# First combine stage of a macaron transformer block: the normalization of rows on ScalarE, its scale and bias on GpSimd, VectorE's steps written out

## Chip, core and metric

One NeuronCore of a Trainium2 chip runs the whole program. The metric is the device time of one execution in microseconds (us), as the median of several runs. Engines: TensorE (PE; PEld are its weight loads), VectorE (DVE), ScalarE (ACT), GpSimd (POOL), and SyncE (SP), which only issues DMAs here.

## What is computed

The reference applies a mixture-of-experts feed-forward layer, an attention layer and the same feed-forward layer again to 16 sequences of 512 tokens with 128 features, each with a residual:

```python
x = L0_attn_x                                   # (16, 512, 128) float32
x = x + 0.5 * _L0_ffn_ref(_layernorm(x), ...)   # 8 experts, top 2, plus a shared one
x = x + _L0_attn_ref(_layernorm(x), ...)        # 16 heads of 8, relative positions
x = x + 0.5 * _L0_ffn_ref(_layernorm(x), ...)

def _layernorm(x, axis=-1, eps=1e-05):
    m = jnp.mean(x, axis=axis, keepdims=True)
    v = jnp.var(x, axis=axis, keepdims=True)
    return (x - m) / jnp.sqrt(v + eps)
```

The change lies where the first feed-forward layer ends and attention begins: the experts' results are added to `x`, each row of 128 features is normalized by the second `_layernorm`, and q, k and v are computed from it by three 128x128 matrices.

## The kernel before

`build` runs `ffn` (dispatch, experts, combine), `attention`, and `ffn` again, one block after the other; each block ends with all engines at a common point. The first `combine` (`last` is False, tiles named `f1c_...`) is the stage of this case. It works on 16 batches (`NB`), one sequence each, of four tiles (`JT`) of 128 rows. For a batch b:

- SyncE loads the experts' outputs `Y` (L994), two batches ahead.
- VectorE adds them to the residual `XR` with the two gates, 8 operations (L1045), takes statistics of the four tiles (L1062) and aggregates them to mean and variance `mv` (L1070).
- GpSimd adds eps (L1030) and raises to the power -1/2, which gives `rs`, a scale for each row (L1032).
- VectorE computes `xn` = (x - mean) * rs, four operations (L1056).
- TensorE transposes the four tiles into `psT` (L1102), ScalarE copies them out as `xT` (L1085), TensorE multiplies by wq, wk and wv (L1106), and ScalarE evacuates q, k and v from `psQ`, each with its bias (L1092). V goes to `Vf`.
- VectorE transposes `Vf` in blocks of 32 (L1067) and SyncE stores the record `rc` (L1009).

Each engine has its own program, made of steps s by its function `emit`, and works on several batches in a step: in VectorE's step s, batch s-1 is combined, `xn` is made for batch s-2, and `Vf` of batch s-3 is transposed, in the order L1045, L1056, L1062, L1067, L1070. ScalarE's and TensorE's steps work on batch s-2 alone. An engine runs its instructions in the order written; semaphores (`s_rs`, `s_C`, `s_tp`, `s_mm`, `s_f` and others) hold it until another engine has come far enough. `xn` has two buffers, `rs` and `mv` four, `psT`, `xT` and each of the three `psQ` one.

`run_steps` writes out the first and the last steps and puts those between into a hardware loop of four steps per lap. In the loop the batch number is a register, so that addresses in `XR`, the gates and the values waited for are computed on the engine. VectorE's loop holds steps 8 to 15, that is the combining of batches 7 to 14.

Of the kernel before, what the change touches and what calls it, by code (L numbers as in the profile page):

```python
# [12 lines left out]
ALU = mybir.AluOpType  # L13
ACT = mybir.ActivationFunctionType
AX = mybir.AxisListType.X

P = 128
# [4 lines left out]
JT = L // P  # L22
NB = NT // JT
# [44 lines left out]
def wait(eng, *pairs):  # L68

    pairs = [(s, v) for s, v in pairs if not (isinstance(v, int) and v <= 0)]  # L70
    for _, v in pairs:
        if not isinstance(v, int):
            eng.compute_val(v)  # L73
    for s, v in pairs:
        eng.wait_ge(s, v)  # L75
# [31 lines left out]
def run_steps(eng, first, last, loop_from, loop_to, emit, u=4):  # L107

    for s in range(first, loop_from):
        emit(Step(s // u, s % u, u))  # L110
    with eng.Fori(loop_from // u, loop_to // u) as i:  # L111
        for r in range(u):
            emit(Step(i, r, u))
    for s in range(loop_to, last):
        emit(Step(s // u, s % u, u))
# [16 lines left out]
def flat(ap):  # L132
    return ap.rearrange("p a b -> p (a b)")
# [45 lines left out]
def ffn(K, tag, last):  # L179

    nc, sb = K["nc"], K["sb"]
    with ExitStack() as c:
        R = dict(
            DD=sb(c, tag + "_pdiff", [P, NT]),
            G1=sb(c, tag + "_gate1", [P, NT]),
            G2=sb(c, tag + "_gate2", [P, NT]),
            run=sb(c, tag + "_fill", [P, E]),
            tab=sb(c, tag + "_tiletab", [1, 2, ET], I32),
            Wh=sb(c, tag + "_Wgu_hi", [P, E * 2 * FF], F32R),
            Wl=sb(c, tag + "_Wgu_lo", [P, E * 2 * FF], F32R),  # L190
            Wd=sb(c, tag + "_Wd", [P, E * FC, P]),
        )
        dispatch(K, tag, R, last)
        experts(K, tag, R)
        combine(K, tag, R, last)
# [759 lines left out]
def combine(K, tag, R, last):  # L955

    nc, T, sb, ps, XR, ident, mhalf, eps, yd, rec = (
        K[k] for k in ("nc", "T", "sb", "ps", "XR", "ident", "mhalf", "eps", "yd", "rec"))
    G1, G2 = R["G1"], R["G2"]
    tag = tag + "c"  # L960
    with ExitStack() as c:
# [5 lines left out]
        KC, KA = 2 * JT, 2 * JT  # L967
        if not last:
            s_A, s_rs, s_C, s_tp, s_xT, s_mm, s_f, s_r, s_bk = (
                S(x) for x in ("stats", "rstd", "normed", "transp", "xT", "qkv", "qkvf", "rec", "scaled"))  # L970
            wq, wk, wv, bq, bk, bv = (K[k] for k in ("wq", "wk", "wv", "bq", "bk", "bv"))
            bks = sb(c, tag + "_bks", [P, 1])
            st = sb(c, tag + "_stats", [P, JT, 6])
            mv = [sb(c, f"{tag}_mv{q}", [P, JT, 2]) for q in range(4)]
            ve = sb(c, tag + "_ve", [P, JT])
            rs = [sb(c, f"{tag}_rs{q}", [P, JT]) for q in range(4)]
            xn = [sb(c, f"{tag}_xn{q}", [P, JT, D]) for q in range(2)]
            xT = sb(c, tag + "_xT", [P, L])
            Vf = [sb(c, f"{tag}_Vf{q}", [P, L]) for q in range(2)]
            rc = [sb(c, f"{tag}_rec{q}", [P, REC]) for q in range(4)]  # L980
            psT = ps(c, tag + "_psT", [P, L])
            psQ = [ps(c, f"{tag}_psQ{q}", [P, L]) for q in range(3)]
# [38 lines left out]
        @block.gpsimd  # L1021
        def _(pool):
            if last:
                return

            def emit(s):
                if s.on(-1, NB):
                    q = s.slot(-1)
                    wait(pool, (s_A, KA * s.n()))
                    nc.gpsimd.tensor_tensor(ve[:], mv[q][:, :, 1], eps[:], ALU.add).then_inc(s_rs, 1)  # L1030
                    wait(pool, (s_rs, 2 * s.n(-1) + 1), (s_C, JT * s.n(-3)))
                    nc.gpsimd.tensor_tensor(rs[q][:], ve[:], mhalf[:], ALU.pow).then_inc(s_rs, 1)  # L1032
            run_steps(pool, 0, NB + 1, 4, NB, emit)

        @block.vector
        def _(dve):
            def emit(s):
                if s.on(-1, NB):
                    q = s.slot(-1)
                    wait(dve, (s_ga[q], 16 * TOPK * (s.lap(-1) + 1)))  # L1040
                    for k, gate in ((0, G1), (1, G2)):
                        for j in range(JT):
                            t = JT * s.n(-1) + j
                            x = XR[:, bass.ds(t, 1), :].rearrange("p o d -> p (o d)")
                            nc.vector.scalar_tensor_tensor(out=x, in0=Y[q][:, k, j, :], scalar=gate[:, bass.ds(t, 1)],  # L1045
                                                           in1=x, op0=ALU.mult, op1=ALU.add).then_inc(s_cb, 1)
                        wait(dve, (s_cb, KC * s.n(-1) + JT * (k + 1)))
                if last:
                    return
                if s.on(-1, NB):  # L1050
                    wait(dve, (s_A, KA * s.n(-1)))
                if s.on(-2, NB):
                    q = s.slot(-2)
                    wait(dve, (s_rs, 2 * s.n(-1)), (s_tp, s.n(-3)))
                    for j in range(JT):
                        nc.vector.tensor_scalar(xn[s.slot(-2, 2)][:, j, :],  # L1056
                                                flat(XR[:, bass.ds(JT * s.n(-2) + j, 1), :]),
                                                mv[q][:, j, 0:1], rs[q][:, j:j + 1], ALU.subtract, ALU.mult
                                                ).then_inc(s_C, 1)
                if s.on(-1, NB):  # L1060
                    for j in range(JT):
                        nc.vector.bn_stats(st[:, j, :], flat(XR[:, bass.ds(JT * s.n(-1) + j, 1), :])).then_inc(s_A, 1)  # L1062
                    wait(dve, (s_A, KA * s.n(-1) + JT))
                if s.on(-3, NB):
                    q, q2 = s.slot(-3), s.slot(-3, 2)
                    wait(dve, (s_f, 3 * s.n(-2)), (s_st[q], 16 * s.lap(-3)))
                    nc.vector.transpose(rc[q][:, 2 * L:3 * L], Vf[q2][:]).then_inc(s_r, 1)  # L1067
                if s.on(-1, NB):
                    for j in range(JT):
                        nc.vector.bn_aggr(mv[s.slot(-1)][:, j, :], st[:, j, :]).then_inc(s_A, 1)  # L1070
            run_steps(dve, 0, NB + 3, 8, NB, emit)

        if last:
            return

        @block.scalar
        def _(act):
            nc.scalar.activation(bks[:], bk[:], ACT.Copy, scale=isq).then_inc(s_bk, 1)
            act.wait_ge(s_bk, 1)

            def emit(s):
                if s.on(-2, NB):
                    q2 = s.slot(-2, 2)
                    wait(act, (s_tp, s.n(-1)), (s_mm, 3 * s.n(-2)))
                    nc.scalar.activation(xT[:], psT[:], ACT.Copy).then_inc(s_xT, 1)  # L1085
                    q = s.slot(-2)
                    wait(act, (s_r, s.n(-3)), (s_st[q], 16 * s.lap(-2)))
                    r = rc[q]
                    for n, (dst, bias, scale) in enumerate(((r[:, 0:L], bq, 1.0), (r[:, L:2 * L], bks, isq),
                                                            (Vf[q2][:], bv, 1.0))):  # L1090
                        wait(act, (s_mm, 3 * s.n(-2) + n + 1))
                        nc.scalar.activation(dst, psQ[n][:], ACT.Identity, bias=bias[:], scale=scale  # L1092
                                             ).then_inc(s_f, 1)
            run_steps(act, 0, NB + 2, 4, NB, emit)

        @block.tensor
# [290 lines left out]
```

## Time and profile before

| | |
|---|---|
| median of 3 timed runs | 2361.47 us (2360.95 to 2361.75) |
| the profiled execution | 2359.22 us, span of its trace 2357.1 us |
| busy share: TensorE, VectorE | 89%, 81% |
| busy share: ScalarE, GpSimd | 53%, 46% |
| granted TensorE clock over the span | 0.942 of full speed |

The span is cut by the page into 40 slices of 58.9 us; the stage lies in slices 8 and 9, counted from 0. The busy shares are means over stages of very different kinds: most of the span is attention, where TensorE and VectorE are both near 100%, and they say little on a stage of 100 us. Such a stage is read from the timelines, engine by engine: which of them has no idle time in a step, and for whom the others wait.

### The profile page before, as it was taken

To read this page: it belongs to the slowest core of one execution; us is meant where nothing else is said; L and a number is where in the kernel's file an instruction comes from. 1 tells how busy PE (TensorE), PEld (TensorE's weight loads), DVE (VectorE), ACT (ScalarE), POOL (GpSimd) and SP (SyncE) were. 2 spreads that over 40 slices of the span, in tenths; PEclk is the share of its full clock that TensorE was granted. 3 is DMA by queue.
4 is the path that set the end of the run, shared out by engine and by line. 5 is a ranking of instruction groups with operands and counts; after the bars stand their busy time and mean duration, and the time that the engine had idled before them with its cause. 6 is when DMAs were issued, how large, how long until landed. Compare 5 with 4: busy or idle time off the path is not lost. (4 is left out here: it accounts for less than half of the span.)

```text
span 2357.1 us, 64584 instructions
## 1 busy us (share of the span) xinstructions
PE 2092.9 (89%) x23200; PEld 1274.9 (54%) x23201; DVE 1911.4 (81%) x3636; ACT 1258.8 (53%) x2992; POOL 1084.8 (46%) x1890
## 2 busy tenths in 40 slices
PE   7944999946999999999999999999998897499990
PEld 5634999922344444444444444444444564499990
DVE  6843666667999999999999999999998677366666
ACT  3423555524666666666666666666665233355550
POOL 4774666522343344344333443343432477466650
PEclk7977999978999999999999999999999799799995
DMA  5242222157310111011101111021000234222217
GB/s 157 74 103 64 72 71 72 54 171 224 63 26 13 38 37 37 2 38 38 37 18 22 38 37 32 7 55 38 7 6 8 92 102 100 64 72 71 72 54 220
DMA packets 171223, 147.72 MB, mean 63 GB/s; under 512 B 52002, under 2 KB 145826, under 8 KB 170722
## 3 DMA queue, kind: packets, MB, share of 16 engines
q1 hardware_dynamic: 149504, 107.26, 17.8%
q0 software_dynamic: 17280, 35.56, 4.8%
q8 instruction: 161, 2.64, 0.5%
q10 hardware_dynamic: 4194, 1.58, 0.4%
q14 instruction: 84, 0.69, 0.1%
HBM read 83.86 MB, written 60.45 MB: 61 GB/s over the span
## 5 line engine op out<-in xcount | busy, mean ns | idle before, releaser
L1242 PE MATMUL ps_scores<-c_relw,stat_rel 64*64 64x512 f32 x4096 | 958.1, 600 | 0.0
L1323 ACT ACTIVATE probs<-ps_scores,neg_max 128x512 f32<-128x512 f32 x1024 | 695.2, 683 | 434.6 <-DVE neg_max L1296 433.4
L1277 DVE STREAM_TRANSPOSE probs_T<-probs 128x1024 f32<-128x1024 f32 x512 | 628.7, 1228 | 4.9 <-ACT probs L1323 4.8
L1296 DVE TENSOR_REDUCE neg_max<-ps_scores 128x2 f32<-128x1024 f32 x512 | 615.0, 1201 | 20.3 <-PE ps_scores L1242 13.2
L1230 PE MATMUL ps_scores<-keys,stat_keys 64*64 64x512 f32 x2560 | 599.9, 598 | 4.6 <-ACT probs L1323 4.6
L1242 PEld LDWEIGHTS ps_scores<-c_relw,stat_rel 64*64 64x64 f32 x4096 | 288.2, 132 | 259.4 <-issue 197.3
L1230 PE MATMUL ps_scores<-c_KT,stat_keys 64*64 64x512 f32 x1536 | 362.7, 603 | 11.5 <-POOL stat_rel L1186 6.3
L1184 POOL TENSOR_TENSOR stat_keys<-queries_by_head,c_mask 128x128 f32<-128x128 f32 x320 | 152.4, 476 | 460.8 <-PE ps_scores L1242 460.8
L1207 PEld LDWEIGHTS ps_values<-probs_T,values_diag 128*32 128x32 f32 x8192 | 209.5, 110 | 208.5 <-issue 204.5
L1207 PE MATMUL ps_values<-probs_T,values_diag 128*32 128x128 f32 x8192 | 277.6, 277 | 3.5 <-DVE probs_T L1277 3.5
L1230 PEld LDWEIGHTS ps_scores<-keys,stat_keys 64*64 64x64 f32 x2560 | 164.2, 131 | 141.9 <-issue 130.3
L1184 POOL TENSOR_TENSOR stat_keys<-c_QA,c_mask 128x128 f32<-128x128 f32 x192 | 91.4, 476 | 282.7 <-PE ps_scores L1242 272.0
L1323 ACT ACTIVATION_READ_ACCUMULATOR probs<-ps_scores,neg_max 128x1 f32 x1024 | 200.9, 196 | 0.0
L822 POOL DMA_INDIRECT expert_out<-f2x_Ys,f2x_to x142 | 144.3, 1016 | 56.8 <-issue 54.8
L822 POOL DMA_INDIRECT expert_out<-f1x_Ys,f1x_to x142 | 142.6, 1004 | 56.6 <-issue 54.6
L341 POOL DMA_INDIRECT dispatched<-f2d_n,f2d_idx x128 | 123.5, 965 | 68.3 <-issue 40.5
L1230 PEld LDWEIGHTS ps_scores<-c_KT,stat_keys 64*64 64x64 f32 x1536 | 99.6, 132 | 99.5 <-issue 91.3
L341 POOL DMA_INDIRECT dispatched<-f1d_n,f1d_idx x128 | 124.8, 975 | 55.6 <-issue 41.7
L1186 POOL TENSOR_TENSOR stat_rel<-queries_by_row,c_mask 128x128 f32<-128x128 f32 x320 | 137.2, 429 | 0.0
L851 PE MATMUL f1x_psGU<-f1x_Xh,f1x_Th 128*128 128x256 f32 x426 | 126.9, 298 | 0.4 <-DVE f1x_Xl L905 0.4
L851 PE MATMUL f2x_psGU<-f2x_Xh,f2x_Th 128*128 128x256 f32 x426 | 126.6, 297 | 0.2 <-DVE f2x_Xl L905 0.2
L852 PE MATMUL f1x_psGU<-f1x_Xl,f1x_Th 128*128 128x256 f32 x426 | 120.9, 284 | 0.0
(268 smaller groups left out, 3595.2 us busy)
## 6 DMA issues: line engine op xcount, KB each, us to landing
qkv_record<-f1c_rec SPq DMA_DIRECT2D x16, 768.0 KB, 3.8
f1x_Xs<-dispatched SPq DMA_DIRECT2D x71, 129.0 KB
f2x_Xs<-dispatched SPq DMA_DIRECT2D x71, 129.0 KB
f1c_Y<-expert_out SPq DMA_DIRECT2D x32, 256.0 KB, 4.0
f2c_Y<-expert_out SPq DMA_DIRECT2D x32, 256.0 KB, 4.3
keys<-qkv_record SPq DMA_DIRECT2D x20, 256.0 KB
attn_out_T<-attn_out SPq DMA_DIRECT2D x16, 256.0 KB, 2.0
c_Os<-attn_out_T SPq DMA_DIRECT2D x16, 256.0 KB, 3.7
```

The source lines that it names most:

```text
L341: pool.indirect_dma_start(xd, bass.IndirectOffsetOnAxis(idx[:, k, t:t + 1], 0), n0[k][s % NR][:, j, :], None).then_inc(s_sc[s % 4], 16)
L822: pool.indirect_dma_start(yd, bass.IndirectOffsetOnAxis(to[q8][:, g:g + 1], 0), Ys[q8][:, g, :], None).then_inc(s_st[q], 16)
L851: nc.tensor.matmul(dst, wh, Xh[q][:], start=True, stop=False)
L852: nc.tensor.matmul(dst, wh, Xl[q][:], start=False, stop=False)
L1184: nc.gpsimd.tensor_tensor(SK[u % NS][:], qk, mk, ALU.mult).then_inc(s_ex, 1)
L1186: nc.gpsimd.tensor_tensor(SR[u % NS][:], qr, mr, ALU.mult).then_inc(s_ex, 1)
L1207: nc.tensor.matmul(psV[G % 2][32 * hh:32 * hh + 32, 0, :, :].rearrange("p t a -> p (t a)"), w[:, hh, r, :, :].rearrange("p k d -> p (k d)" ...
L1230: m = nc.tensor.matmul(out, SK[n // 2 % NS][p, h, :, :].rearrange("p h a -> p (h a)"), KT[q][p, h, :], start=True, stop=False)
L1242: m = nc.tensor.matmul(out, SR[n // 2 % NS][p, h, :, :].rearrange("p h a -> p (h a)"), R[p, w0:w0 + L], start=False, stop=True)
L1277: nc.vector.transpose(PT[G % 2][:, :, 2 * pair:2 * pair + 2, :, :].rearrange("p r i h a -> p r (i h a)"), Pr[U % NPAIR][:].rearrange("p i ...
L1296: nc.vector.reduce_max(nmx[U % NPAIR][:], psS[U % NPAIR][:], AX, negate=True).then_inc(s_mx, 1)
L1323: nc.scalar.activation(Pr[s][:, n % 2, :], psS[s][:, n % 2, :], ACT.Exp, bias=nmx[s][:, n % 2:n % 2 + 1], accum_out=rs[:, G % 2, tt:tt + 1 ...
```

## The change

ScalarE now makes `xn`, as Identity(scale * x + bias), where scale is `rs` and bias is `sh` = -mean * rs, both a value for each row. GpSimd gets two operations more per batch: `nm` = -mean, and `sh` = nm * rs. VectorE's four operations at L1056 are gone, and its steps in this stage are all written out, with no loop. ScalarE's new operations stand at the end of its step s and are for batch s-1; in the loop their addresses in `XR` come from a register.

```diff
+            nm = sb(c, tag + "_nm", [P, JT])
+            sh = [sb(c, f"{tag}_sh{q}", [P, JT]) for q in range(4)]
+            KN = 4
...
@@ gpsimd, emit(s)
-                    wait(pool, (s_A, KA * s.n()))
+                    wait(pool, (s_A, KA * s.n()), (s_rs, KN * s.n(-1)))
                     nc.gpsimd.tensor_tensor(ve[:], mv[q][:, :, 1], eps[:], ALU.add).then_inc(s_rs, 1)
-                    wait(pool, (s_rs, 2 * s.n(-1) + 1), (s_C, JT * s.n(-3)))
+                    nc.gpsimd.tensor_scalar(nm[:], mv[q][:, :, 0], -1.0, None, ALU.mult).then_inc(s_rs, 1)
+                    wait(pool, (s_rs, KN * s.n(-1) + 2), (s_C, JT * s.n(-4)))
                     nc.gpsimd.tensor_tensor(rs[q][:], ve[:], mhalf[:], ALU.pow).then_inc(s_rs, 1)
+                    wait(pool, (s_rs, KN * s.n(-1) + 3))
+                    nc.gpsimd.tensor_tensor(sh[q][:], nm[:], rs[q][:], ALU.mult).then_inc(s_rs, 1)
@@ vector, emit(s)
-                if s.on(-2, NB):
-                    q = s.slot(-2)
-                    wait(dve, (s_rs, 2 * s.n(-1)), (s_tp, s.n(-3)))
-                    for j in range(JT):
-                        nc.vector.tensor_scalar(xn[s.slot(-2, 2)][:, j, :],
-                                                flat(XR[:, bass.ds(JT * s.n(-2) + j, 1), :]),
-                                                mv[q][:, j, 0:1], rs[q][:, j:j + 1], ALU.subtract, ALU.mult
-                                                ).then_inc(s_C, 1)
...
-            run_steps(dve, 0, NB + 3, 8, NB, emit)
+            if last:
+                run_steps(dve, 0, NB + 3, 8, NB, emit)
+            else:
+                for n in range(NB + 3):
+                    emit(Step(n // 4, n % 4))
@@ scalar, emit(s), behind the three evacuations of batch s-2
+                if s.on(-1, NB):
+                    q = s.slot(-1)
+                    wait(act, (s_rs, KN * s.n()), (s_tp, s.n(-2)))
+                    for j in range(JT):
+                        nc.scalar.activation(xn[s.slot(-1, 2)][:, j, :], flat(XR[:, bass.ds(JT * s.n(-1) + j, 1), :]),
+                                             ACT.Identity, bias=sh[q][:, j:j + 1], scale=rs[q][:, j:j + 1]).then_inc(s_C, 1)
```

ScalarE's program in the first steps of the stage, before: the copy of `xT` and three evacuations of a batch, then the copy of the next.

```order
L1085 ACTIVATE f1c_xT<-f1c_psT 128x512
L1092 ACTIVATE f1c_rec<-f1c_psQ,c_bq 128x512
L1092 ACTIVATE f1c_rec<-f1c_psQ,f1c_bks 128x512
L1092 ACTIVATE f1c_Vf<-f1c_psQ,c_bv 128x512
L1085 ACTIVATE f1c_xT<-f1c_psT 128x512
```

The same place now:

```order
L1100 ACTIVATE f1c_xn<-residual,f1c_sh,f1c_rs 128x128 x4
L1087 ACTIVATE f1c_xT<-f1c_psT 128x512
L1094 ACTIVATE f1c_rec<-f1c_psQ,c_bq 128x512
L1094 ACTIVATE f1c_rec<-f1c_psQ,f1c_bks 128x512
L1094 ACTIVATE f1c_Vf<-f1c_psQ,c_bv 128x512
L1100 ACTIVATE f1c_xn<-residual,f1c_sh,f1c_rs 128x128 x4
L1087 ACTIVATE f1c_xT<-f1c_psT 128x512
```

The four `xn` of a batch stand between V of the batch before and `xT` of their own batch. VectorE's program in its loop, before, from the normalization on (REGISTER_ALU are instructions on registers; `c_bq`, `c_bv` above are the biases of q and v):

```order
L73 REGISTER_ALU x2
L1056 TENSOR_SCALAR f1c_xn<-residual,f1c_mv,f1c_rs 128x128 x4
L1062 BN_STATS f1c_stats<-residual 128x6 x4
L73 REGISTER_ALU
L1067 STREAM_TRANSPOSE f1c_rec<-f1c_Vf 128x512
L1070 BN_AGGR f1c_mv<-f1c_stats 128x2 x4
```

And one step of it now:

```order
L1051 SCALAR_TENSOR_TENSOR residual<-f1c_Y,f_gate,residual 128x128 x8
L1060 BN_STATS f1c_stats<-residual 128x6 x4
L1065 STREAM_TRANSPOSE f1c_rec<-f1c_Vf 128x512
L1068 BN_AGGR f1c_mv<-f1c_stats 128x2 x4
L1051 SCALAR_TENSOR_TENSOR residual<-f1c_Y,f_gate,residual 128x128 x8
```

The four `xn` and all register instructions are gone from it.

## Rows read from the trace of the kernel before

**Rows 1.** The page's slices: TensorE busy tenths, and its granted clock in tenths.
```profile
PE   7944999946999999999999999999998897499990
...
PEclk7977999978999999999999999999999799799995
```

**Rows 2.** ScalarE's timeline (start, duration, instruction, [idle before]): first and last `Vf`.
```profile
501.56 0.69 ACT L1092 ACTIVATE f1c_Vf<-f1c_psQ,c_bv 128x512 f32<-128x512 f32 x1 [1.02 <-PE f1c_psQ L1106]
...
582.02 0.69 ACT L1092 ACTIVATE f1c_Vf<-f1c_psQ,c_bv 128x512 f32<-128x512 f32 x1 [0.17 <-PE f1c_psQ L1106]
```

**Rows 3.** VectorE's timeline of one unrolled step.
```profile
508.38 2.28 DVE L1045 SCALAR_TENSOR_TENSOR residual<-f1c_Y,f_gate,residual 128x128 f32<-128x128 f32 x8
510.70 1.11 DVE L1056 TENSOR_SCALAR f1c_xn<-residual,f1c_mv,f1c_rs 128x128 f32<-128x128 f32 x4
511.73 0.87 DVE L1062 BATCH_NORM_STATS2 f1c_stats<-residual 128x6 f32<-128x128 f32 x4
512.62 0.71 DVE L1067 STREAM_TRANSPOSE f1c_rec<-f1c_Vf 128x512 f32<-128x512 f32 x1
513.26 0.34 DVE L1070 BATCH_NORM_AGGREGATE f1c_mv<-f1c_stats 128x2 f32<-128x6 f32 x4
```

**Rows 4.** ScalarE's timeline of the same step, and the next xT.
```profile
507.43 0.60 ACT L1085 ACTIVATE f1c_xT<-f1c_psT 128x512 f32<-128x512 f32 x1 [0.81 <-PE f1c_psT L1102]
509.24 0.69 ACT L1092 ACTIVATE f1c_rec<-f1c_psQ,c_bq 128x512 f32<-128x512 f32 x1 [1.22 <-PE f1c_psQ L1106]
...
510.96 0.69 ACT L1092 ACTIVATE f1c_Vf<-f1c_psQ,c_bv 128x512 f32<-128x512 f32 x1 [0.17 <-PE f1c_psQ L1106]
512.56 0.60 ACT L1085 ACTIVATE f1c_xT<-f1c_psT 128x512 f32<-128x512 f32 x1 [0.91 <-PE f1c_psT L1102]
```

**Rows 5.** TensorE's timeline, the transposes between them.
```profile
511.87 0.66 PE L1102 MATMUL f1c_psT<-ident,f1c_xn 128*128 128x128 f32 x4 [0.94 <-DVE f1c_xn L1056]
```

**Rows 6.** VectorE's timeline, `xn` in a looped step.
```profile
538.80 1.12 DVE L1056 TENSOR_SCALAR f1c_xn<-residual,f1c_mv,f1c_rs 128x128 f32 x4 [0.55 <-DVE residual L1045]
```

**Rows 7.** TensorE's timeline, the transposes of a looped step.
```profile
528.50 0.66 PE L1102 MATMUL f1c_psT<-ident,f1c_xn 128*128 128x128 f32 x4 [1.50 <-DVE f1c_xn L1056]
```

**Rows 8.** The end of the stage: ScalarE's timeline, then TensorE's.
```profile
574.19 0.60 ACT L1085 ACTIVATE f1c_xT<-f1c_psT 128x512 f32<-128x512 f32 x1 [1.01 <-PE f1c_psT L1102]
...
578.49 0.60 ACT L1085 ACTIVATE f1c_xT<-f1c_psT 128x512 f32<-128x512 f32 x1
...
577.80 0.66 PE L1102 MATMUL f1c_psT<-ident,f1c_xn 128*128 128x128 f32 x4
```

**Rows 9.** ScalarE's groups by form (busy us, mean ns); its timeline in dispatch.
```profile
L872 ACT ACTIVATE f2x_Xf<-f2x_psX,beta_col,gamma_col 128x256 f32<-128x256 f32 x71 | 40.0, 564 | 2.6 <-PE f2x_psX L834 2.6
...
L1313 ACT ACTIVATE recip_out<-ps_values 128x128 f32<-128x128 f32 x64 | 17.1, 267 | 6.8 <-PE ps_values L1214 6.8
...
L624 ACT ACTIVATE f2d_nT<-f2d_psT,beta_col,gamma_col 128x512 f32<-128x512 f32 x16 | 11.7, 773 | 37.1 <-PE f2d_psT L675 37.1
...
L632 ACT ACTIVATE f1d_n<-f1d_n 128x512 f32<-128x512 f32 x16 | 9.1, 613 | 0.0
...
51.76 1.45 ACT L624 ACTIVATE f1d_nT<-f1d_psT,beta_col,gamma_col 128x512 f32<-128x512 f32 x2 [2.36 <-PE f1d_psT L675]
```

**Rows 10.** GpSimd's timeline of one batch.
```profile
508.54 0.21 POOL L1030 TENSOR_TENSOR f1c_ve<-f1c_mv,eps 128x4 f32<-128x4 f32 x1 [3.83 <-DVE f1c_mv L1070]
508.83 1.01 POOL L1032 TENSOR_TENSOR f1c_rs<-f1c_ve,minus_half 128x4 f32<-128x4 f32 x1
```

**Rows 11.** Windows: length, busy us of each engine, granted clock (PEclk), DMA share, GB/s.
```profile
502.25:582.71 80.46, 57.66 (x147) 24.05 (x146) 68.20 (x283) 39.43 (x60) 17.07 (x28) 0.92 0.76 235
519.35:522.75 3.40, 3.40 (x6) 1.17 (x5) 3.33 (x14) 1.37 (x2) 0.76 (x1) 0.51 0.95 303
```

**Rows 12.** ScalarE's timeline in the second of these windows.
```profile
519.55 0.69 ACT L1092 ACTIVATE f1c_rec<-f1c_psQ,c_bq 128x512 f32<-128x512 f32 x1 [1.26 <-PE f1c_psQ L1106]
...
522.92 0.69 ACT L1092 ACTIVATE f1c_Vf<-f1c_psQ,c_bv 128x512 f32<-128x512 f32 x1 [0.98 <-PE f1c_psQ L1106]
```

## The prediction

> **What bounds the kernel now.** I read the page first, for the place of the stage. The TensorE row of the slices shows a hole in slices 8 and 9, between the expert stage and the long attention stage, and the clock row below it is under full speed there [rows 1]. That hole holds the stage that the change touches. Next I read the ScalarE timeline for its two ends: the first V evacuation (`Vf`) starts at 501.56 and the sixteenth at 582.02 [rows 2]. So 15 steps of one batch each take 80.46 us, 5.36 us a step. Attention starts only when this stage has ended, and ends of stages add up, so a microsecond won or lost here is one of the kernel.
>
> Then I asked which engine sets the step. VectorE's timeline of one step has no idle time between its five groups: combine 2.28, normalize 1.11, statistics 0.87, the V transpose 0.71, aggregates 0.34 [rows 3]. ScalarE in the same step waits for TensorE: transposes arrive at 507.43 and at 512.56, 5.13 us apart, and TensorE in turn sat idle for 0.94 us until VectorE's `xn` [rows 4, 5]. So VectorE is the bound at 5.13 us where its steps are unrolled. Inside its loop (batches 7 to 14) register instructions stand between its operations, and it idles up to 0.55 us ahead of `xn` [rows 6]; TensorE's wait for `xn` grows to 1.50 there [rows 7].
>
> Last I looked at the end of the stage, where VectorE has no batch left to combine. There xT follows xT after 578.49 - 574.19 = 4.30 us, and the transposes of the last batch (577.80) run while V of the batch before is still being evacuated [rows 8]. That 4.30 is the floor of the ScalarE-TensorE pair, and it holds only since TensorE can transpose the next batch beneath ScalarE's evacuations.
>
> **The change part by part.**
>
> VectorE loses the four `xn` instructions. From the starts of the groups that is 511.73 - 510.70 = 1.03 us of its step, so its step becomes 5.13 - 1.03 = 4.10 us; unrolling it takes away the waits of the loop as well [rows 3, 6]. This only helps if VectorE stays the bound.
>
> ScalarE gains four ACTIVATEs of 128x128 with a scale and a bias per row. The trace has this form at 512 and 256 columns: 773 and 564 ns [rows 9]. The slope is 209 ns for 256 columns, so 128 columns give 564 - 105 = 459 ns. These rows read PSUM; of two plain copies of 512 columns the one that reads SBUF takes 613 ns, against 0.60 us for xT, so I add 15 ns: 0.475 us [rows 4, 9]. Two of the 773 ns form back to back take 1.45, so each starts 0.10 before the one ahead ends, and four take 3 x 0.375 + 0.475 = 1.6 us [rows 9]. The bounds: 4 x 0.475 = 1.9 if nothing overlaps; and, if the row operands cost nothing, the 267 ns of a 128x128 copy without them, 3 x 0.167 + 0.267 = 0.77 [rows 9]. I take 1.6, since it is worked out from the same kind of instruction. For the same instruction the Trainium skill ("ScalarE: Activation LUTs", What ACT_TABLE_LOAD costs) gives 186 ns plus 0.833 ns per column plus about 93 ns for each pointer operand, and an overlap of about 93 ns. By it one takes 479 ns and the four an estimated 1.64 us, and the sum below would be 0.6 us larger. No table load comes in: the function, Identity, is the one that the evacuations use already.
>
> Where those 1.6 us lie decides the sign. The order on ScalarE puts `xn` of batch b+1 behind the three evacuations of batch b, and ahead of xT of batch b+1. TensorE's transposes of b+1 need that `xn`, and xT needs those transposes. So nothing of batch b+1 can run beneath the evacuations of b any more: the pair ScalarE-TensorE becomes one closed ring. One turn of it at full clock, by starts:
> from the first `xn` to the end of the fourth, 1.6; to the transposes' start 0.06 (510.70 + 1.11 = 511.81, to 511.87) [rows 3, 5]; the transposes 0.66 and 0.03 to xT (512.53 to 512.56) [rows 4, 5]; xT to the first evacuation, 509.24 - 507.43 = 1.81, in which ScalarE waits for TensorE [rows 4]; first to third evacuation, 510.96 - 509.24 = 1.72 [rows 4]; the third evacuation until the next instruction may start, 0.69 - 0.10 = 0.59 [rows 4, 9].
> Sum: 1.6 + 0.06 + 0.69 + 1.81 + 1.72 + 0.59 = 6.47 us. That is above VectorE's 4.10 and above the 5.36 of now. Fifteen steps: 15 x 6.47 = 97.1, against 80.46: **+16.6 us**.
>
> GpSimd gains two small operations (`nm`, `sh`). A small one takes 0.21 and starts 0.29 before the next; the power takes 1.01 [rows 10]. Its path becomes 0.29 + 0.29 + 1.09 + 0.21 = 1.9 us where it was 1.3. Is it hidden? VectorE ends the aggregates of a batch about 0.71 + 0.34 = 1.05 after a `Vf`; with 1.9 behind it the scale and bias stand 3.0 us after that `Vf`, and ScalarE wants them one ring, 6.47, after it. Slack 3.4 us, so I cost it at nothing. If `nm` (a form that this trace doesn't show) took as long as the power, 1.01, it would still be hidden. The wait that it puts on GpSimd has nothing queued behind it.
>
> The first batch has no cover: the two new GpSimd operations (0.58) and 1.6 - 1.1 = 0.5 for the slower `xn`, less what VectorE's combine of batch 1, which stands ahead of `xn` today, took. From nothing to 1.1; I take **+0.5 us**. The stores, the loads of Y and the preloads on the DMA queue keep their order, and wait for the same evacuations; what stands behind the last `Vf` is unchanged.
>
> TensorE's clock is the open term. Over the 80.46 us the granted clock is 0.92 [rows 11]. Full speed, 2.4 GHz, is 1.00 and the lower level, 1.2 GHz, is 0.50, so 0.08 / 0.5 = 16% or 13 us were at the lower level. One such stretch is 519.35 to 522.75, at 0.51 [rows 11], so there were about four in 15 steps, one in the unrolled steps and three in the looped ones. In that stretch the first to third evacuation takes 522.92 - 519.55 = 3.37 us, against 1.72 [rows 4, 12]: 1.65 us. Now VectorE hides a part of it, since TensorE is not the bound; in the ring every bit of it is paid. What the engine did before the falls: it sat idle for about 1 to 1.5 us ahead of the transposes and 0.7 behind them, in steps of 5.1 to 5.7 us, a third of the time and more [rows 5, 7]. In the ring it sits idle for 0.59 + 1.6 + 0.06 = 2.25 and 0.7 of 6.47, or 45%. So it will fall more often than now, from one in four or five of the unrolled steps and three in eight of the looped. I take one in two: 7 falls at 1.6 us, **+11.2 us**. Bounds: no fall, 0; one in every step, 15 x 1.6 = 24.
>
> Sum: 16.6 + 0.5 + 11.2 = **+28.3 us**. The profiled execution took 2359.22 us (span 2357.1 and some 2 around it), and would become 2387.5. The median of the timed runs, 2361.47, lies 2.25 above it, so the forecast for the median is 2361.47 + 28.3 = 2389.8.
>
> **The rivals.**
>
> *The clock is low in every step.* For it: the ring leaves TensorE the longest idle time yet, and once a step is slow its idle parts are no shorter. Against it: now it came back at once after each fall. It gives 16.6 + 0.5 + 24 = +41.1, 2402.6.
>
> *The row operands cost nothing on ScalarE.* Four `xn` in 0.77 and a ring of 5.64: 15 x 5.64 - 80.46 = +4.1, with 0.5 and four falls 6.4, +11.0: 2372.5. Against it are two rows at 773 and 564 ns that fit one line far above the plain copy.
>
> *The other side: `xn` fits in ScalarE's idle time.* ScalarE waits 1.22 us ahead of each first evacuation and 0.91 ahead of xT, 2.1 us a step, more than 1.6 [rows 4]. If the ring doesn't close, so that transposes still run beneath the evacuations, the bound is the larger of VectorE's 4.10 and the pair's 4.30 [rows 8], and 15 x (5.36 - 4.30) = 15.9 us are won: 2345.6. It decides at the point where `xn` of the next batch starts: it wins if that is ahead of the evacuations, and loses if it is behind them. The written order says behind, and ScalarE's timeline shows no instruction that overtook another.
>
> *The step doesn't get longer, since something else covers it,* for instance fewer falls of the clock and faster matmuls: within 0.2% of now. I see no row for it.
>
> **How the numbers follow.** Forecast (3 to 11 falls, `xn` from 1.3 to 1.9): 0.66. Low clock in every step: 0.17. Cheap `xn`: 0.10. All three are slower by over 0.2% (4.7 us, about what a measurement of this kernel can tell from no change): 0.93. Faster 0.04, same 0.03. The likeliest gives 2389.8. The low end takes `xn` at 1.3 us and no fall, 15 x 6.17 - 80.46 + 0.5 = +12.6, 2374; the high end 17 falls or 15 with a dearer `xn`, some +44, 2405.
>
> **What would show it.** In the changed profile: `xn` on ScalarE at about 0.47 us each, four in 1.6; xT to xT 6.5 us in steps at full clock; 1.2 us of idle time ahead of the first evacuation as now, and none ahead of `xn`, which shows the rs and sh to be early; TensorE idle for 2.2 us ahead of the transposes; VectorE idle for 2.4 us a step ahead of its V transpose; a mean granted clock under 0.92; the last `Vf` at about 610. If xT follows xT at 4.3, or transposes start before the third evacuation, the ring isn't closed and I am wrong in sign. If the step at full clock is 5.6, the price of the row operands was wrong; if it is right and the end is past 622 or before 602, the count of falls was.

## The result, and the profile after

The changed kernel takes 2411.34 us (median of 6 runs, 2408.58 to 2412.15), the kernel before 2361.21 us (6 runs, 2358.74 to 2361.75): ratio 1.021, 95% interval 1.0199 to 1.0221. It is 50 us slower. The sign was forecast; the size, +28 us with a range up to 2405, was not.

The page's slices of the changed kernel, as [rows 1] of the one before:

```profile
PE   7945999856699999999999999999999798399990
...
PEclk8977999966799999999999999999999799699995
```

TensorE's hole, slices 8 and 9 before, reaches into slice 10 now (a slice is 60.2 us here), and the granted clock in these three is at six and seven tenths. ScalarE's timeline, its first and its last `Vf`, which answer to [rows 2]:

```profile
503.64 0.69 ACT L1094 ACTIVATE f1c_Vf<-f1c_psQ,c_bv 128x512 f32<-128x512 f32 x1 [1.02 <-PE f1c_psQ L1114]
...
634.91 0.69 ACT L1094 ACTIVATE f1c_Vf<-f1c_psQ,c_bv 128x512 f32<-128x512 f32 x1 [0.17 <-PE f1c_psQ L1114]
```

The 15 steps take 634.91 - 503.64 = 131.27 us, against 80.46: 50.8 us more, the whole loss. The rest is small. The stage began 1.4 us later in this execution, the first `Vf` came 0.7 us later still, and what stands between the last `Vf` and the first instruction of ScalarE in attention took 5.2 us in both. From there to the end it was 1766.3 us, against 1769.8; over the ten profiled kernels of this case, in all of which that part of the program is the same, it lies between 1766 and 1773, so this is scatter. 1.4 + 0.7 + 50.8 - 3.5 = 49.4 us, which is 2406.5 - 2357.1, the difference of the two spans.

One step on ScalarE, as [rows 4]:

```profile
539.24 1.63 ACT L1100 ACTIVATE f1c_xn<-residual,f1c_sh,f1c_rs 128x128 f32 x4
541.63 0.60 ACT L1087 ACTIVATE f1c_xT<-f1c_psT 128x512 f32<-128x512 f32 x1 [0.75 <-PE f1c_psT L1110]
544.39 0.69 ACT L1094 ACTIVATE f1c_rec<-f1c_psQ,c_bq 128x512 f32<-128x512 f32 x1 [2.17 <-PE f1c_psQ L1114]
546.10 0.69 ACT L1094 ACTIVATE f1c_rec<-f1c_psQ,f1c_bks 128x512 f32<-128x512 f32 x1 [1.02 <-PE f1c_psQ L1114]
547.80 0.69 ACT L1094 ACTIVATE f1c_Vf<-f1c_psQ,c_bv 128x512 f32<-128x512 f32 x1 [1.02 <-PE f1c_psQ L1114]
548.39 1.64 ACT L1100 ACTIVATE f1c_xn<-residual,f1c_sh,f1c_rs 128x128 f32 x4
```

The four `xn` follow `Vf` with no idle time ahead of them (no bracket), so the scale and the bias are there early. They take 1.63 us. Then ScalarE waits 0.75 us for the transposes, 2.17 for the first product and 1.02 ahead of each of the other two. From `xn` to `xn` it is 9.15 us; over the 15 steps, xT follows xT after 8.24 to 9.15 us. TensorE in that step, as [rows 5]:

```profile
540.93 0.66 PE L1110 MATMUL f1c_psT<-ident,f1c_xn 128*128 128x128 f32 x4 [2.31 <-ACT f1c_xn L1100]
542.27 2.08 PE L1114 MATMUL f1c_psQ<-f1c_xT,c_wq 128*128 128x512 f32 x2 [0.69 <-ACT f1c_xT L1087]
...
545.85 1.92 PE L1114 MATMUL f1c_psQ<-f1c_xT,c_wv 128*128 128x512 f32 x2
```

It sat idle for 2.31 us until `xn`, and each product takes 1.9 to 2.1 us, where the trace of before has 1.02 to 1.12 in most steps. That is the lower level of the clock. The window from the end of the first `Vf` to the end of the last, as [rows 11]:

```profile
504.33:635.60 131.27, 86.33 (x150) 33.59 (x150) 53.78 (x227) 62.85 (x120) 27.81 (x56) 0.70 0.46 144
```

The granted clock is 0.70. With 1.00 and 0.50 for its two levels, 0.30 / 0.5 = 60% of these 131 us were at the lower one; before it was 16%. VectorE's and GpSimd's timelines, as [rows 3, 10]:

```profile
548.58 0.71 DVE L1065 STREAM_TRANSPOSE f1c_rec<-f1c_Vf 128x512 f32<-128x512 f32 x1 [5.07 <-issue]
```

```profile
513.67 0.21 POOL L1033 TENSOR_TENSOR f1c_ve<-f1c_mv,eps 128x4 f32<-128x4 f32 x1 [6.02 <-DVE f1c_mv L1068]
513.85 0.33 POOL L1034 TENSOR_SCALAR f1c_nm<-f1c_mv 128x4 f32<-128x4 f32 x1
514.26 1.25 POOL L1036 TENSOR_TENSOR f1c_rs<-f1c_ve,minus_half 128x4 f32<-128x4 f32 x1
515.59 0.26 POOL L1038 TENSOR_TENSOR f1c_sh<-f1c_nm,f1c_rs 128x4 f32<-128x4 f32 x1
```

VectorE waits 5.07 us ahead of its V transpose, for ScalarE's `Vf` (the profile shows no releaser, but the transpose starts 0.09 us after that `Vf` ends). GpSimd's path is 515.59 + 0.26 - 513.67 = 2.18 us long.

### The profile page after: what moved, and what is told of

Same layout as the page of the kernel before. It is cut to its first block and busy times, and to the rows that moved or that the text cites. A ratio compares the mean times of both kernels' runs of the same rounds, so it can differ in the third digit from the quotient of the medians.

```text
span 2406.5 us, 64586 instructions
## 1 busy us (share of the span) xinstructions
PE 2120.0 (88%) x23200; PEld 1281.9 (53%) x23201; DVE 1895.7 (79%) x3572; ACT 1284.0 (53%) x3056; POOL 1094.9 (45%) x1922
## 3 DMA queue, kind: packets, MB, share of 16 engines
q8 instruction: 161, 2.64, 0.5%
```

## The experiments

**Theory**: the place of `xn` on ScalarE closes a ring through ScalarE and TensorE of about 6.5 us at full clock; and the idle time that TensorE has in that ring lets its clock fall in every step. **Rivals**: VectorE's written-out steps cost something themselves; GpSimd's longer path does; ScalarE has too little room for `xn` at any place; the clock has another cause. Each experiment changes one thing against the kernel that it names, except that of the V transpose, which says what else it changes. Each time is the median, and the ratio is to the kernel before, run beside it: 2360.28 us for the written-out steps, the filled idle time, the shorter `xn` and the two moves together, 2360.26 for the other four.

### VectorE's steps written out, nothing else

```diff
-            run_steps(dve, 0, NB + 3, 8, NB, emit)
+            if last:
+                run_steps(dve, 0, NB + 3, 8, NB, emit)
+            else:
+                for n in range(NB + 3):
+                    emit(Step(n // 4, n % 4))
```

> Only VectorE's steps are written out; xn stays on VectorE, GpSimd is as before. My theory: the loss of the whole change comes from the place of xn on ScalarE, and the unrolling by itself saves the waits of the loop, up to 0.55 us in each of 8 steps: 2361 - 4 = 2357 us. Rival (the unrolled code itself costs, by its length): above 2361, up to the 2411 of the whole change.

Measured: 2357.08 us, ratio 0.9986 (0.9976 to 0.9995). The window of its 15 steps:

```profile
501.90:578.05 76.15, 53.30 (x146) 22.36 (x146) 68.19 (x283) 39.67 (x61) 17.11 (x28) 0.98 0.79 248
```

76.15 us, 5.08 a step, and a clock of 0.98. This part of the change is a gain of 3 us. The loss lies in the other part.

### GpSimd's part, nothing else

The kernel before, with GpSimd's `nm` and `sh` as in the change, and VectorE's `xn` waiting for all four operations (`sh` is not used). Of the edit, VectorE's line:

```diff
-                    wait(dve, (s_rs, 2 * s.n(-1)), (s_tp, s.n(-3)))
+                    wait(dve, (s_rs, KN * s.n(-1)), (s_tp, s.n(-3)))
```

> The kernel before, with GpSimd's part of the change alone: nm and sh are computed and not used, and xn, still on VectorE, waits for all four operations. It bounds what the longer path on GpSimd costs. My theory: VectorE has the combine of the next batch, 2.3 us, between the aggregates and xn, and GpSimd's path grows to 2.2 us, so only the last batch pays, about 1 us: 2361 to 2362. Rival (GpSimd's path is on the way of every step): above 2368.

Measured: 2361.33 us, ratio 1.0001 (0.9991 to 1.001). VectorE's timeline at `xn` (unrolled step):

```profile
511.93 1.12 DVE L1062 TENSOR_SCALAR f1c_xn<-residual,f1c_mv,f1c_rs 128x128 f32<-128x128 f32 x4 [0.26 <-POOL f1c_sh L1038]
```

GpSimd's path is on the way here, by 0.26 us a step. I had it just hidden, 2.2 us beneath a combine of 2.3, and left out the two hand-overs: VectorE's combine starts at 509.39 and takes 2.28, GpSimd starts 0.16 us after it, ends 2.18 later at 511.73, and `xn` starts 0.20 behind that. From first to last `Vf` it is 82.22 us in this trace against 80.46; the medians of the whole kernel differ by 1.1 us, which is within the interval. In the changed kernel, where `xn` is wanted later, it is hidden altogether.

### TensorE's idle time filled

The changed kernel, with matmuls of zeros into a spare PSUM bank behind the three products of each batch (the lines that declare `psD` and `zero` are left out here).

```diff
+                    for _ in range(12):
+                        nc.tensor.matmul(psD[:, P:L], zero[:, 0:P], zero[:], start=True, stop=True, skip_group_check=True)
```

> The changed kernel, with 12 additional bf16 matmuls of 384 columns of zeros on TensorE behind the three of q, k and v of each batch, into a PSUM bank that nobody reads; they fill its idle time. My theory: the ring of 6.5 us a step costs about 17 us, and the other 33 us are the low clock, which follows from TensorE's idle time. With that time filled the granted clock of the stage is near 1.00, xT follows xT at 6.5 us, and the time is 2411 - 33 = 2378 us. Rival (the clock has another cause, or the matmuls aren't what a step waits for): the clock stays near 0.6, and the time at 2411 or, since the additional matmuls stand ahead of the transposes, above it.

Measured: 2377.48 us, ratio 1.0073 (1.0056 to 1.0089). TensorE's and ScalarE's timelines, and the window:

```profile
542.98 2.11 PE L1118 MATMUL f1c_psD<-c_zero 128*128 128x384 bf16 x12
545.45 0.66 PE L1112 MATMUL f1c_psT<-ident,f1c_xn 128*128 128x128 f32 x4 [0.36 <-ACT f1c_xn L1102]
```

```profile
546.14 0.60 ACT L1089 ACTIVATE f1c_xT<-f1c_psT 128x512 f32<-128x512 f32 x1 [0.75 <-PE f1c_psT L1112]
547.96 0.69 ACT L1096 ACTIVATE f1c_rec<-f1c_psQ,c_bq 128x512 f32<-128x512 f32 x1 [1.22 <-PE f1c_psQ L1116]
...
549.67 0.69 ACT L1096 ACTIVATE f1c_Vf<-f1c_psQ,c_bv 128x512 f32<-128x512 f32 x1 [0.17 <-PE f1c_psQ L1116]
550.26 1.64 ACT L1102 ACTIVATE f1c_xn<-residual,f1c_sh,f1c_rs 128x128 f32 x4
552.64 0.60 ACT L1089 ACTIVATE f1c_xT<-f1c_psT 128x512 f32<-128x512 f32 x1 [0.75 <-PE f1c_psT L1112]
```

```profile
504.88:602.34 97.46, 82.00 (x334) 39.94 (x332) 53.77 (x227) 62.87 (x121) 27.80 (x56) 1.00 0.62 194
```

This run splits the loss. The instructions on ScalarE and their order are those of the changed kernel, and so is the wait for `xn` (TensorE's transposes start 0.05 us after its end). The clock is 1.00 throughout. xT follows xT at 552.64 - 546.14 = 6.50 us, in every step from the second on. So the ring at full clock costs 97.46 - 80.46 = 17.0 us, and the clock costs 131.27 - 97.46 = 33.8 us, 2.25 a step. TensorE did more work here and the kernel became 34 us faster. Nothing but TensorE's idle time was taken away: its clock falls for want of work.

### A shorter `xn`

The changed kernel, `xn` a plain copy (scale and bias of the rows are left out).

```diff
-                                             ACT.Identity, bias=sh[q][:, j:j + 1], scale=rs[q][:, j:j + 1]).then_inc(s_C, 1)
+                                             ACT.Copy, scale=1.0).then_inc(s_C, 1)
```

> The changed kernel, with xn as a plain copy: no scale and bias of a row (this part of the computation is left out). By the 128x128 copy of 267 ns four take 0.8 us instead of 1.6. My theory: the ring gets shorter by 0.85 us a step, 13 us in all, at least: 2398 us; and since TensorE's idle time ahead of the transposes falls from 2.3 to 1.5 us, which it had in looped steps of the kernel before, the clock should also come back in a part of the steps, down to 2385. Rival (xn's length isn't on the path): 2411.

Measured: 2380.98 us, ratio 1.0089 (1.0072 to 1.0106), 30 us less than the changed kernel. ScalarE's group of `xn` in a step at full clock, TensorE's transposes behind it, and the window:

```profile
548.90 0.90 ACT L1100 ACTIVATE f1c_xn<-residual 128x128 f32 x4
550.54 0.60 ACT L1087 ACTIVATE f1c_xT<-f1c_psT 128x512 f32<-128x512 f32 x1 [0.75 <-PE f1c_psT L1110]
```

```profile
549.85 0.65 PE L1110 MATMUL f1c_psT<-ident,f1c_xn 128*128 128x128 f32 x4 [1.57 <-ACT f1c_xn L1100]
```

```profile
502.16:604.73 102.57, 68.71 (x150) 28.28 (x150) 53.78 (x227) 51.76 (x120) 27.81 (x56) 0.83 0.59 184
```

`xn` takes 0.90 in place of 1.63 us, and TensorE idles 1.57 us in place of 2.31. Steps of 7.45, 7.3 and 5.76 us take turns: one in three is at full clock. By the 5.76, 15 steps at full clock are 86.4 us, 11 less than 97.5; the clock adds 102.57 - 86.4 = 16 where it added 34. So 0.73 us off the ring saved 11 us directly and 18 by the clock: the second effect is the larger. My lower bound for it, 2385, was still too high.

### `xn` ahead of the evacuations

The changed kernel, with ScalarE's block of `xn` of batch s-1 taken from the end of its step and put between xT and the evacuations of batch s-2:

```diff
                     nc.scalar.activation(xT[:], psT[:], ACT.Copy).then_inc(s_xT, 1)
+                if s.on(-1, NB):
+                    q = s.slot(-1)
+                    wait(act, (s_rs, KN * s.n()), (s_tp, s.n(-2)))
+                    for j in range(JT):
...
+                if s.on(-2, NB):
                     q = s.slot(-2)
```

> The changed kernel with one move only: on ScalarE the four xn of the next batch stand ahead of the three evacuations; VectorE's aggregates stay behind its V transpose. My theory: this closes another ring. From the end of a Vf: VectorE's V transpose and aggregates and GpSimd's four operations 3.3 us, xn 1.6, three evacuations 1.8: 6.7 us a step, 101 us for 15, 2361 + 21 = 2382 us; TensorE's work lies beneath it, so that the clock costs little, up to 5 us. Rival (it is enough that xn stands ahead of the evacuations): 2355 us, as with both moves.

Measured: 2380.73 us, ratio 1.0085 (1.0069 to 1.0102). ScalarE's and VectorE's timelines, and the window:

```profile
540.83 1.65 ACT L1092 ACTIVATE f1c_xn<-residual,f1c_sh,f1c_rs 128x128 f32 x4 [2.97 <-POOL f1c_sh L1038]
...
543.52 0.67 ACT L1101 ACTIVATE f1c_Vf<-f1c_psQ,c_bv 128x512 f32<-128x512 f32 x1
...
547.65 1.65 ACT L1092 ACTIVATE f1c_xn<-residual,f1c_sh,f1c_rs 128x128 f32 x4 [2.76 <-POOL f1c_sh L1038]
```

```profile
537.47 0.71 DVE L1065 STREAM_TRANSPOSE f1c_rec<-f1c_Vf 128x512 f32<-128x512 f32 x1 [2.73 <-issue]
```

```profile
503.36:602.32 98.96, 67.33 (x147) 28.32 (x146) 53.78 (x227) 56.97 (x116) 27.81 (x56) 0.81 0.62 191
```

`xn` now waits 2.97 us for GpSimd's `sh`. Traced back: `sh` comes from the aggregates, these stand behind the V transpose on VectorE, and this waits for a `Vf` (the transpose starts 0.09 us after that `Vf` ends), which stands behind the `xn` before on ScalarE. That is another ring, of 6.81 us from `xn` to `xn` (547.65 - 540.83 = 6.82) where 6.7 was expected; the mean of the 15 steps is 98.96 / 15 = 6.60, since the last step, 4.09, has no `xn` in it. The clock is 0.81 and costs little here: the steps are as long as this ring, in which TensorE has no part, and in twelve of the steps `Vf` follows `Vf` in 6.81 to 6.83 us, whether the products of the batch are slow or not. So the rival fell: it is not enough that `xn` stands ahead of the evacuations. This order alone still loses 20 us.

### The same, with the aggregates ahead of the V transpose

On ScalarE as in the last run; besides, on VectorE the block of `bn_aggr` changes places with that of the V transpose.

```diff
+                if s.on(-1, NB):
+                    for j in range(JT):
+                        nc.vector.bn_aggr(mv[s.slot(-1)][:, j, :], st[:, j, :]).then_inc(s_A, 1)
                 if s.on(-3, NB):
...
-                if s.on(-1, NB):
-                    for j in range(JT):
-                        nc.vector.bn_aggr(mv[s.slot(-1)][:, j, :], st[:, j, :]).then_inc(s_A, 1)
```

> The changed kernel with two moves: on ScalarE the four xn of the next batch stand ahead of the three evacuations, behind xT; on VectorE the aggregates of a batch stand ahead of the V transpose. My theory (it is the order that closes the ring): transposes run beneath the evacuations again, the step is the larger of VectorE's 4.1 us and the 4.3 of the pair ScalarE-TensorE, and the time is 2361 - 16 = 2345 us, some us more where the clock still falls. Rival (xn on ScalarE is too long wherever it stands): ScalarE's 1.6 us add to the 4.3, 5.9 us a step, 2361 + 8 = 2369 us or more.

Measured: 2354.53 us, ratio 0.9975 (0.9965 to 0.9986). The rival fell, since `xn` on ScalarE is no loss by itself; but of the expected 16 us only 6 came. ScalarE's timeline over two steps, and the window:

```profile
528.52 0.59 ACT L1087 ACTIVATE f1c_xT<-f1c_psT 128x512 f32<-128x512 f32 x1
529.08 1.65 ACT L1092 ACTIVATE f1c_xn<-residual,f1c_sh,f1c_rs 128x128 f32 x4
...
532.62 0.59 ACT L1087 ACTIVATE f1c_xT<-f1c_psT 128x512 f32<-128x512 f32 x1
535.08 1.65 ACT L1092 ACTIVATE f1c_xn<-residual,f1c_sh,f1c_rs 128x128 f32 x4 [1.86 <-POOL f1c_sh L1038]
...
538.34 0.58 ACT L1087 ACTIVATE f1c_xT<-f1c_psT 128x512 f32<-128x512 f32 x1
```

```profile
503.52:577.73 74.21, 53.48 (x147) 23.61 (x146) 54.56 (x223) 57.60 (x117) 21.94 (x52) 0.95 0.81 255
```

From xT to xT it is 4.10 and then 5.72 us, and in the long step `xn` waits 1.86 us for `sh`. I had looked for rings of one step only. This one spans two: from `Vf`, by VectorE's V transpose, combine, statistics and aggregates of a later batch (0.1 + 0.6 + 2.3 + 0.9 + 0.5), by GpSimd's 2.0 and 0.1 until `xn`, `xn`'s 1.55 and the evacuations' 1.8, 9.85 us in all, to the `Vf` two batches on. Measured are 4.10 + 5.72 = 9.82.

### The V transpose one step later

The kernel of the last run, with four `Vf` buffers in place of two; VectorE transposes V of batch s-4 in its step s, and so has one step more. ScalarE's hardware loop starts four steps later.

```diff
-                if s.on(-3, NB):
-                    q, q2 = s.slot(-3), s.slot(-3, 2)
-                    wait(dve, (s_f, 3 * s.n(-2)), (s_st[q], 16 * s.lap(-3)))
-                    nc.vector.transpose(rc[q][:, 2 * L:3 * L], Vf[q2][:]).then_inc(s_r, 1)
+                if s.on(-4, NB):
+                    q = s.slot(-4)
+                    wait(dve, (s_f, 3 * s.n(-3)), (s_st[q], 16 * s.lap(-4)))
+                    nc.vector.transpose(rc[q][:, 2 * L:3 * L], Vf[q][:]).then_inc(s_r, 1)
...
-                for n in range(NB + 3):
+                for n in range(NB + 4):
...
-                    wait(act, (s_r, s.n(-3)), (s_st[q], 16 * s.lap(-2)))
+                    wait(act, (s_r, s.n(-5)), (s_st[q], 16 * s.lap(-2)))
...
-            run_steps(act, 0, NB + 2, 4, NB, emit)
+            run_steps(act, 0, NB + 2, 8, NB, emit)
```

> The kernel with xn and the aggregates moved ahead, and besides, VectorE transposes V of a batch one step later (four Vf buffers in place of two). In the run without it steps of 4.1 and 5.7 us take turns, 4.95 on average, and xn waits up to 1.9 us for GpSimd's sh. My theory: a second, looser ring through VectorE, Vf of a batch -> V transpose -> combine, statistics, aggregates of a later batch -> GpSimd -> xn -> Vf, 9.7 us for two steps. One step more of room for the V transpose opens it: 4.3 us a step, 2361 - 16 = 2345 us, up to 2350 where the clock falls. Rival (something else, the loads of Y or the clock, gives the 5.7): no change against the run without it, 2354.5.

Measured: 2342.71 us, ratio 0.9927 (0.991 to 0.9943). This version beats both kernels, the one before by 17.5 us. ScalarE's timeline, VectorE's, and the window:

```profile
540.88 0.59 ACT L1086 ACTIVATE f1c_xT<-f1c_psT 128x512 f32<-128x512 f32 x1
541.35 1.64 ACT L1091 ACTIVATE f1c_xn<-residual,f1c_sh,f1c_rs 128x128 f32 x4
542.89 0.67 ACT L1100 ACTIVATE f1c_rec<-f1c_psQ,c_bq 128x512 f32<-128x512 f32 x1
...
544.40 0.69 ACT L1100 ACTIVATE f1c_Vf<-f1c_psQ,c_bv 128x512 f32<-128x512 f32 x1 [0.17 <-PE f1c_psQ L1114]
544.98 0.59 ACT L1086 ACTIVATE f1c_xT<-f1c_psT 128x512 f32<-128x512 f32 x1
```

```profile
540.80 0.38 DVE L1064 BATCH_NORM_AGGREGATE f1c_mv<-f1c_stats 128x2 f32<-128x6 f32 x4
541.09 0.68 DVE L1068 STREAM_TRANSPOSE f1c_rec<-f1c_Vf 128x512 f32<-128x512 f32 x1
541.70 2.27 DVE L1051 SCALAR_TENSOR_TENSOR residual<-f1c_Y,f_gate,residual 128x128 f32<-128x128 f32 x8
...
552.15 2.31 DVE L1051 SCALAR_TENSOR_TENSOR residual<-f1c_Y,f_gate,residual 128x128 f32<-128x128 f32 x8 [2.16 <-DMA f1c_Y<-expert_out]
```

```profile
503.97:565.62 61.65, 48.75 (x146) 22.86 (x146) 50.40 (x207) 57.70 (x116) 21.52 (x50) 1.00 0.98 296
```

All steps but the first take 4.10 to 4.12 us, written out or in ScalarE's loop. VectorE has nothing idle in them, as was worked out for its step without `xn`, 4.10. But the pair ScalarE-TensorE needs as much: xT to the first evacuation 1.81, to the third 1.72, until the next xT 0.59 [rows 4], 4.12 in all. It is the pair that holds the step, and VectorE just keeps pace: GpSimd's `sh` stands 2.2 us before its `xn` starts (543.24 and 545.46), and when VectorE idled 2.16 us for a load of `Y` (at 552.15), xT still followed xT in 4.1 us. The DMA share is 0.98 in this window, so the transfers have next to no room left either. The clock stays at 1.00 with no filling. The same `xn` on the same engine, at 1.64 us, costs 50 us behind the evacuations, and ahead of them, with the two moves on VectorE and the two more `Vf` buffers, the kernel gains 17.

### The clock in the kernel before

The kernel before, with 4 of the matmuls of zeros per batch (declarations left out).

```diff
+                    for _ in range(4):
+                        nc.tensor.matmul(psD[:, P:L], zero[:, 0:P], zero[:], start=True, stop=True, skip_group_check=True)
```

> The kernel before, with 4 additional bf16 matmuls of 384 columns of zeros behind those of q, k and v of each batch. It tells what the four falls of the clock cost there, where VectorE sets the step. My theory: VectorE hides most of them; the clock of the stage rises from 0.92 to about 1.00, the time falls by 0 to 4 us, to 2357 to 2361. Rival (the falls cost there what they cost in the ring, 2.3 us each): 2352 us.

Measured: 2361.71 us, ratio 0.9999 (0.999 to 1.0009).

```profile
502.91:582.87 79.96, 63.13 (x210) 28.35 (x208) 68.18 (x283) 39.90 (x60) 17.08 (x28) 0.98 0.76 236
```

The clock rose from 0.92 to 0.98 and the 15 steps took 79.96 us for 80.46. What the added matmuls cost by themselves isn't separated here, but the trace of the kernel before agrees. In its low stretch of [rows 11], VectorE's V transpose is held up:

```profile
523.70 0.71 DVE L1067 STREAM_TRANSPOSE f1c_rec<-f1c_Vf 128x512 f32<-128x512 f32 x1 [0.83 <-DVE f1c_stats L1062]
```

It starts 0.09 us behind the end of its `Vf` (522.92 + 0.69 [rows 12]); the statistics that the profile names were done at 522.86. In the three low steps of the loop its wait is 0.19, 0.34 and 0.21, where 0.19 to 0.22 is what it has in the other looped steps. So the four falls cost about 1 us in all where VectorE sets the step; in the ring a low step costs 2.25 us on average.

## Why the prediction was right in sign and wrong in size

The step that failed is the term for TensorE's clock: 7 falls at 1.6 us, +11.2, where the runs show +33.8, 15 low steps at 2.25. The other terms were forecast at 17.1 us (16.6 and 0.5) and are 17.7 (17.0 by the run with the filled idle time, and 0.7), so the sign came from the mechanism and not by luck.

- **Who sets the step before**: right. VectorE without `xn` works 4.11 us a step with nothing idle (4.10 forecast) once the rings are open, and the unrolling by itself brought 3 us.
- **The price of `xn`**: right. Forecast 0.475 us each and 1.6 for four; the group's mean is 481 ns, and four take 1.63 to 1.65. By the figures of the Trainium skill ("ScalarE: Activation LUTs", What ACT_TABLE_LOAD costs) it was 479 ns and an estimated 1.64; the trace agrees.
- **The ring**: right. 6.47 us were forecast and 6.50 measured with the clock held up, which is +17.0 us for 15 steps where the sum had +16.6.
- **GpSimd costed at nothing, the first batch at 0.5 us**: right, though its path is 2.18 us and not 1.9. The first `Vf` came 0.7 us later in the stage, of the same size.
- **The clock**: here the sum failed. It had +11.2 us, measured were +33.8. Both factors were too small. *The count*: I took 7 low steps of 15, from how often the clock fell in the steps of before. It was low in some part of every step: xT follows xT after 8.24 us at the least, against 6.50 at full clock. I had noted that TensorE would idle for 2.25 us ahead of the transposes in place of 1 to 1.5, but raised the count only from 4 to 7. The shorter `xn` shows how steep it is in fact: with 1.57 us of idle time one step in three is at full clock, with 2.31 none is, and with the 0.36 us left by the filling all but the first are. *The price of a fall*: 1.6 us, from the spread between the first and the third evacuation [rows 12]. That stretch began at the second product of its batch. In the ring the first one is slow as well: from xT to the first evacuation it is 544.39 - 541.63 = 2.76 us, against 1.81 [rows 4], 0.95 more; with 547.80 - 544.39 = 3.41 against 1.72, 1.69 more, a step that is low from xT on costs 2.64 us, as 9.15 is to 6.50. The first batch of the kernel before shows this, ScalarE idling 2.17 us ahead of its first evacuation; I didn't use it:

```profile
498.15 0.69 ACT L1092 ACTIVATE f1c_rec<-f1c_psQ,c_bq 128x512 f32<-128x512 f32 x1 [2.17 <-PE f1c_psQ L1106]
```

By the mean clocks, the stage had 13 us at the lower level before (16% of 80.46), some 3.3 at each fall, and has 79 us now (60% of 131.27), 5.3 a step: more falls, and longer ones.
- **The range**: its upper bound for the clock was one fall in every step at 1.6 us, 24 us, and so was built on the wrong price. With 2.25 it would have been 34 us, and 2361.5 + 17 + 34 = 2412.5 would have been the price of the rival "low in every step". That rival, which had 0.17, is what happened, at 2411 and not at its 2402.6.
- **The other side of the sign**: that `xn` in ScalarE's idle time would win is no chance that the changed kernel had. As a rule, "it wins if that is ahead of the evacuations" was wrong: with `xn` ahead and nothing else it lost 20 us, by a ring through VectorE and GpSimd that the prediction doesn't have. It takes the two moves on VectorE besides, and then 2342.7 was measured where 2345.6 was the price. That price is near for a reason that doesn't hold: its 4.30 us a step, read as the floor of the pair [rows 8], was a wait of VectorE's last `xn` for GpSimd:

```profile
576.63 1.11 DVE L1056 TENSOR_SCALAR f1c_xn<-residual,f1c_mv,f1c_rs 128x128 f32<-128x128 f32 x4 [1.40 <-POOL f1c_rs L1032]
```

It ends at 577.74, the transposes start at 577.80. The pair's own step is 4.12 [rows 4], and the 15 steps became 80.46 - 61.65 = 18.8 us shorter, not 15.9.

## What to carry to other kernels

Before work is moved to an engine with room to spare, follow the ring that it closes: from its result, through the engines that use it, back to the instruction that stands ahead of it in the same engine's order. What counts is whether some other engine's work can still run beneath it, and a ring can span two steps or more. If TensorE is in the ring, count with the price of the low clock for all its work in it, since the idle time that the ring gives TensorE brings the clock down, and then time taken off the ring may count more than once: the shorter `xn` took 11 us off and saved 29.

## What the runs showed of the hardware

- TensorE's clock fell here without a long pause. With 2.31 us idle ahead of the transposes and 0.69 behind them in each step it was at the lower level for 60% of 131 us (0.70); with 0.36 and 0.69, the same instructions on ScalarE and a filled gap, it stayed at 1.00.
- Matmuls of zeros that nobody reads, 2.1 us of them a step, made the changed kernel 34 us faster. In the kernel before, 0.8 us of them a step changed nothing (2361.71 us beside 2360.26).
- GpSimd's power on 128x4 elements takes 1.01 us in the kernel before and 1.25 in most batches of the changed one, where `nm` takes 0.33. It is not the third operation by itself: in the last batch, with the same operations in the same order and VectorE idle behind its aggregates, they take 0.20, 0.23, 1.04 and 0.20. In the kernel before it is 1.01 beside VectorE's combine as well, so the cause stays open.

```profile
619.78 1.04 POOL L1036 TENSOR_TENSOR f1c_rs<-f1c_ve,minus_half 128x4 f32<-128x4 f32 x1
```
